# A fp32 gated attention and channel-mix block on 8 cores: order of small operations at the hand-over between the last attention steps and the output projection

### Which function is being tuned?

```python
def reference(x, ctx, g_xattn, g_ffn, Wq, Wk, Wv, Wo, W_r, W_k, W_v, mu_r, mu_k):   # x, ctx: (16, 512, 512) float32
    # 16 heads of 64; scores masked where |query - key| > 128
    x = x + tanh(g_xattn[0]) * (banded_attention(layernorm(x) @ Wq, ctx @ Wk, ctx @ Wv) @ Wo)
    y = layernorm(x)
    y_prev = concatenate([zeros, y[:, :-1, :]], axis=1)
    xr, xk = mu_r * y + (1 - mu_r) * y_prev, mu_k * y + (1 - mu_k) * y_prev
    x = x + tanh(g_ffn[0]) * (sigmoid(xr @ W_r) * (square(relu(xk @ W_k)) @ W_v))
    return x
```

### What does the change do?

1. SyncE: the doubling of k for step 15 is issued ahead of the loads of o5 and o6 and of the store of step 12's heads, which stood before it; those three follow it, with the load of heads tile (0, 2) between them.
2. The split of chunk o5 moves from step 14 to behind the first scores of step 15. By the rule that assigns loads to steps, the load of mk0 moves one step later too, behind a store and a load of heads.
3. Two low parts move from GpSimd to VectorE: chunk o4, and the two kept pairs of heads tile (0, 1), which get a semaphore of their own that the projection of that tile waits for. GpSimd keeps the six other pairs of that tile.
4. GpSimd makes the low parts of mr1 and mr2 once x's tiles of entry 0 are normalised, ahead of the first four shifts and no longer behind them.
5. For heads tile (1, 0) the early high and low part of the six far pairs, which stood ahead of the last step's lower-half copies, is taken back: far and kept pairs are done together at the tile's own unit.

The diff:

```diff
@@ -129,12 +129,12 @@
         v = [job("v", s % BATCHES, 1, t) for t in range(TILES)] if s in (PAIRS, PAIRS + 1) else []
         if s == LAST - 1:
             return ([turn[0], ka, score[0], turn[1], kb, score[1]] + early
-                    + [turn[2], ("heads", 0, 1), ("proj", 0, 0, 0), score[2]] + late + [value[0], score[3], value[1]])
+                    + [turn[2], ("heads", 0, 1), ("proj", 0, 0, 0), score[2], value[0], score[3], value[1]])
         heads = [("heads", 0, 0)] if s == LAST - 2 else []
         return ([turn[0], ka, score[0], turn[1], kb, score[1]] + v[0:1] + early + [turn[2]] + qa + [score[2]] + late
                 + qb + v[1:2] + [value[0], score[3]] + heads + v[2:3] + [value[1]] + v[3:4])
     if s == LAST:
-        return ([turn[0], score[0]] + early[0:1] + late[0:1]
+        return ([turn[0], score[0], split(*SPLITS[LAST - 1][1])] + early[0:1] + late[0:1]
                 + [("proj", 0, 1, 0), turn[1], score[1], ("proj", 0, 0, 1), turn[2], ("heads", 0, 2), score[2], ("proj", 0, 1, 1), value[0]]
                 + early[1:] + [score[3], ("proj", 0, 2, 0), ("heads", 0, 3), value[1]] + late[1:])
     return ([turn[0], ("proj", 0, 2, 1), turn[1]] + early + [("proj", 0, 3, 0), turn[2], ("norm", 0, 0), ("norm", 0, 1),
@@ -161,7 +161,7 @@
 
 BY_VECTOR = [c for n, c in enumerate(CHUNKS[:15]) if n not in (6, 8, 9, 10, 12)]
 VECTOR_IN_START = len(BY_VECTOR)
-BY_VECTOR += [("o", 6)]
+BY_VECTOR += [("o", 4), ("o", 6)]
 BY_POOL = [c for c in CHUNKS if c not in BY_VECTOR]
 HEADS_BY_POOL = [(0, 0), (0, 1)]
 WARM_UP = 5
@@ -342,7 +342,7 @@
 
         heads_loaded = [sem(f"heads_loaded{i}") for i in range(2)]
         heads_hi, proj_full, x1_ready = sem("heads_hi"), sem("proj_full"), sem("x1_ready")
-        heads_lo = sem("heads_lo")
+        heads_lo, second_kept_lo = sem("heads_lo"), sem("second_kept_lo")
         ln_step2, rstd_ready2, xn_ready = sem("ln_step2"), sem("rstd_ready2"), sem("xn_ready")
         xn_turned, xnT_ready = sem("xn_turned"), sem("xnT_ready")
         shift_ready, mix_ready, mix_hi, mix_lo = sem("shift_ready"), sem("mix_ready"), sem("mix_hi"), sem("mix_lo")
@@ -507,14 +507,19 @@
                 if s < LAST:
                     double_k(s + 1)
                 if s == LAST - 1:
+                    for c in loads.get(s, []):
+                        load_chunk(c)
                     load_heads(0, 2)
+                    store_heads(s - 2)
                 if s == LAST:
                     load_heads(0, 3)
                 if s + 2 <= LAST:
                     stack_q(s + 2)
                 if s == LAST - 2:
                     load_heads(0, 1)
-                if s <= LAST:
+                if s == LAST - 2:
+                    pass
+                elif s <= LAST:
                     for c in loads.get(s + 1, []):
                         load_chunk(c)
                     if s - 1 in SPILLED:
@@ -655,6 +660,8 @@
                 n = TILES * b + t
                 if half in (None, 0):
                     pe.wait_ge(heads_lo, n + 1)
+                    if n == 1:
+                        pe.wait_ge(second_kept_lo, 1)
                     if n >= 2:
                         pe.wait_ge(x1_ready, n - 1)
                     else:
@@ -825,7 +832,7 @@
                 act.wait_ge(pv_low, 2 * s + h + 1)
                 act.activation(low_half[h * HEAD:(h + 1) * HEAD, :], out_ps[h][HEAD:P, :], ACT.Copy).then_inc(pv_half, 1)
 
-            def heads_hi_far(b, t):
+            def heads_hi_part(b, t):
                 n = TILES * b + t
                 act.wait_ge(heads_loaded[t % 2], 16 * (n // 2 + 1))
                 if n >= 2:
@@ -833,15 +840,9 @@
                 else:
                     act.wait_ge(job_full, job_value(("q", LAST_OF_FIRST)))
                 act.activation(heads_p[:, t % 2, HI, 0:PAIRS - KEPT, :], heads_raw[:, t % 2, :, :], ACT.Copy).then_inc(heads_hi, 1)
-
-            def heads_hi_kept(b, t):
                 act.wait_ge(pv_done, 2 * (LAST_OF[b] + 1))
                 act.activation(heads_p[:, t % 2, HI, PAIRS - KEPT:, :], heads_kept[b][:, :, t * P:(t + 1) * P],
                                ACT.Copy).then_inc(heads_hi, 1)
-
-            def heads_hi_part(b, t):
-                heads_hi_far(b, t)
-                heads_hi_kept(b, t)
 
             def turned_xn(b, t):
                 act.wait_ge(xn_turned, TILES * b + t + 1)
@@ -880,11 +881,7 @@
                 elif kind == "turn":
                     turned_hi(*what)
                 elif kind == "values":
-                    if tuple(what) == (LAST, 0):
-                        heads_hi_far(1, 0)
                     lower_half(*what)
-                elif kind == "heads" and tuple(what) == (1, 0):
-                    heads_hi_kept(1, 0)
                 elif kind == "heads":
                     heads_hi_part(*what)
                 for s, i in EXPS_AFTER.get(n, []):
@@ -994,22 +991,20 @@
                 dve.tensor_tensor(heads_of(s)[h * HEAD:(h + 1) * HEAD, :], out_ps[h][0:HEAD, :], low_half[h * HEAD:(h + 1) * HEAD, :],
                                   ALU.add).then_inc(pv_done, 1)
 
-            def heads_lo_far(b, t):
+            def heads_lo_part(b, t):
                 dve.wait_ge(heads_hi, 2 * (TILES * b + t) + 1)
                 hi, lo = (heads_p[:, t % 2, a, :, :] for a in (HI, LO))
                 far = PAIRS - KEPT
                 dve.tensor_tensor(lo[:, 0:far, :], heads_raw[:, t % 2, :, :], hi[:, 0:far, :].bitcast(F32), ALU.subtract)
-
-            def heads_lo_kept(b, t):
-                hi, lo = (heads_p[:, t % 2, a, :, :] for a in (HI, LO))
-                far = PAIRS - KEPT
                 dve.wait_ge(heads_hi, 2 * (TILES * b + t + 1))
                 dve.tensor_tensor(lo[:, far:, :], heads_kept[b][:, :, t * P:(t + 1) * P], hi[:, far:, :].bitcast(F32),
                                   ALU.subtract).then_inc(heads_lo, 1)
 
-            def heads_lo_part(b, t):
-                heads_lo_far(b, t)
-                heads_lo_kept(b, t)
+            def second_tile_kept_lo():
+
+                dve.wait_ge(heads_hi, 4)
+                hi, lo = (heads_p[:, 1, a, PAIRS - KEPT:, :] for a in (HI, LO))
+                dve.tensor_tensor(lo, heads_kept[0][:, :, P:2 * P], hi.bitcast(F32), ALU.subtract).then_inc(second_kept_lo, 1)
 
             def residual(b, t):
                 n = TILES * b + t
@@ -1075,7 +1070,7 @@
             for h in range(2):
                 dve.memset(k_lo[of_head(1 - h), :, h, :].bitcast(F32), 0.0).then_inc(other_rows_zero, 1)
             for n, (kind, *what) in enumerate(PLAN):
-                if kind == "split" and what[0] in BY_VECTOR:
+                if kind == "split" and what[0] in BY_VECTOR and what[0] != ("o", 4):
                     chunk_lo(*what)
                 elif kind == "stats":
                     ln_stats(*what)
@@ -1087,10 +1082,6 @@
                     mask(*what)
                 elif kind == "turn":
                     turned_lo(*what)
-                elif kind == "values" and tuple(what) == (LAST, 0):
-                    heads_lo_far(1, 0)
-                elif kind == "heads" and tuple(what) == (1, 0):
-                    heads_lo_kept(1, 0)
                 elif kind == "heads" and tuple(what) not in HEADS_BY_POOL:
                     heads_lo_part(*what)
                 elif kind == "norm":
@@ -1104,6 +1095,10 @@
                     job_lo_part(job_of_bank)
                 for s, i in NORMS_AFTER.get(n, []):
                     invert(s, i)
+                if (kind, *what) == ("scores", LAST - 1, 2):
+                    chunk_lo(("o", 4))
+                elif (kind, *what) == ("values", LAST - 2, 1):
+                    second_tile_kept_lo()
             dve.wait_ge(tr_full, 6 * (LAST + 1))
             dve.memset(xnT[:, :, 0:1], 0.0).then_inc(small_done, 1)
             dve.wait_ge(small_loaded, 16 * 4)
@@ -1163,11 +1158,17 @@
                 hi, lo = chunk_parts(chunk)
                 pool.tensor_tensor(out=lo, in0=staged(chunk)[0], in1=hi.bitcast(F32), op=ALU.subtract).then_inc(split_by_pool, 1)
 
-            def heads_lo_part(b, t):
+            def heads_lo_far(b, t):
+                pool.wait_ge(heads_hi, 2 * (TILES * b + t) + 1)
+                hi, lo = (heads_p[:, t % 2, a, :, :] for a in (HI, LO))
+                far = PAIRS - KEPT
+                return pool.tensor_tensor(out=lo[:, 0:far, :], in0=heads_raw[:, t % 2, :, :], in1=hi[:, 0:far, :].bitcast(F32),
+                                          op=ALU.subtract)
+
+            def heads_lo_kept(b, t):
                 pool.wait_ge(heads_hi, 2 * (TILES * b + t + 1))
                 hi, lo = (heads_p[:, t % 2, a, :, :] for a in (HI, LO))
                 far = PAIRS - KEPT
-                pool.tensor_tensor(out=lo[:, 0:far, :], in0=heads_raw[:, t % 2, :, :], in1=hi[:, 0:far, :].bitcast(F32), op=ALU.subtract)
                 pool.tensor_tensor(out=lo[:, far:, :], in0=heads_kept[b][:, :, t * P:(t + 1) * P], in1=hi[:, far:, :].bitcast(F32),
```

(15 more changed lines are left out.)

### What did one profiled run look like?

The page is one execution under the profiler, slowest core; times in us unless marked ns, Lnnn a source line. Parts: engine busy times, 40 slices in busy tenths (PEclk is TensorE's granted clock), DMA queues, the critical chain, the costliest instruction groups (busy, mean ns, idle before and its releaser), DMA issues.

```text
span 382.6 us, 6233 instructions; the slowest of 8 cores (379.6 to 382.6 us)
## 1 busy us (share of the span) xinstructions
PE 370.9 (97%) x1974; PEld 316.9 (83%) x1974; DVE 278.4 (73%) x686; ACT 234.9 (61%) x563; POOL 157.7 (41%) x219
## 2 busy tenths in 40 slices
PE   6899999999999999999999999999999999999996
PEld 4577888998989988888889988877887778888885
DVE  4587868877887779556397778776877988589514
ACT  4344458888888886565478887984756334733410
POOL 1341324365446543413215654774643666151000
PEclk9899999999999999999999999999999999999999
DMA  7954534446554555233325455465075111002002
GB/s 168 332 133 108 132 90 111 108 100 180 167 146 109 159 166 164 55 86 84 83 70 131 116 154 179 105 173 178 27 205 183 34 50 27 2 0 82 29 0 110
DMA packets 29423, 43.40 MB, mean 113 GB/s; under 512 B 4176, under 2 KB 10576, under 8 KB 29392
## 3 DMA queue, kind: packets, MB, share of 16 engines
q1 hardware_dynamic: 29392, 43.01, 41.0%
HBM read 20.98 MB, written 5.24 MB: 69 GB/s over the span
## 4 chain that ended last, share of the span: by engine, by line
PE 83%; DVE 5%; DMA 4%; POOL 4%; ACT 1%; issue 1%; SPq 1%; DVEq 0%; POOLq 0%
PE job L580 22%; PE score L675 9%; PE out L649 8%; PE tr L626 8%; PE job L594 8%; PE out L675 8%; PE job L667 6%; PE score L612 5%; PE score L615 5%; DMA first_stage<-wv 2%; PE out L594 2%; DMA heads_raw<-heads 2%; DVE mixed L1048 1%; POOL probs L1183 1%; POOL wo_second_parts L1164 1%
## 5 line engine op out<-in xcount | busy, mean ns | idle before, releaser
L1183 POOL TENSOR_SCALAR probs<-probs,inv_sums 128x256 f32<-128x256 f32 (+1 forms) x128 | 67.8, 543 | 120.6 <-DVE inv_sums L980 120.6
L808 ACT ACTIVATE probs<-probs,neg_max 128x256 f32<-128x256 f32 (+1 forms) x128 | 70.8, 558 | 17.1 <-DVE neg_max L973 16.8
L986 DVE TENSOR_TENSOR pT<-tr,pT 128x512 fp32r<-128x512 f32 (+1 forms) x96 | 53.1, 594 | 9.6 <-ACT pT L820 8.2
L973 DVE CUSTOM_DVE_ANT_0 probs<-score,band 128x256 f32<-128x256 f32 (+1 forms) x128 | 57.1, 482 | 3.6 <-PE score L615 2.6
L580 PE MATMUL job<-ctxT,wqk 128*128 128x512 f32 x192 | 54.5, 421 | 1.7 <-ACT ctxT L794 0.7
L820 ACT ACTIVATE pT<-tr 128x512 fp32r<-128x512 f32 (+1 forms) x96 | 45.1, 520 | 15.1 <-PE tr L626 14.8
L580 PE MATMUL job<-xT,wqk 128*128 128x512 f32 x180 | 47.2, 399 | 0.0
L626 PE MATMUL tr<-ident,probs 128*128 128x128 f32 x320 | 43.4, 273 | 0.7 <-POOL probs L1183 0.7
L580 PEld LDWEIGHTS job<-ctxT,wqk 128*128 128x128 f32 x192 | 35.2, 196 | 9.6 <-ACT ctxT L794 1.2
L649 PE MATMUL out<-pT,v 128*128 128x256 f32 (+3 forms) x256 | 42.4, 308 | 0.0
L626 PEld LDWEIGHTS tr<-ident,probs 128*128 128x128 f32 x320 | 36.8, 141 | 3.8 <-issue 1.1
(11 more groups left out here) (135 smaller groups left out, 626.3 us busy)
## 6 DMA issues: line engine op xcount, KB each, us to landing
k_twice<-k_hi SPq DMA_DIRECT2D x64, 128.0 KB, 3.1
q_stack<-q_parts SPq DMA_DIRECT2D x64, 128.0 KB, 2.3
heads<-out_sb SPq DMA_DIRECT2D x12, 256.0 KB, 3.5
heads_raw<-heads SPq DMA_DIRECT2D x8, 384.0 KB, 4.2
ring<-wk SPq DMA_DIRECT2D x9, 256.0 KB, 3.4
ring<-wq SPq DMA_DIRECT2D x9, 256.0 KB, 3.0
x<-x SPq DMA_DIRECT2D x8, 256.0 KB, 8.2
ring<-wo SPq DMA_DIRECT2D x8, 256.0 KB, 3.3
```

Source lines behind the costliest of these rows:

```text
L808: act.activation(probs[:, h, score_span(i)], probs[:, h, score_span(i)], ACT.Exp, bias=neg_max[:, c:c + 1], scale=-1.0, accum_out=sums[:, ...
L973: nc.vector.tensor_tensor_reduce(out=probs[:, h, score_span(i)], in0=score_ps[h][:, 0:n], in1=band[:, at_key:at_key + n], scale=-(HEAD ** ...
L986: dve.tensor_tensor(pT[:, h, LO, first:first + n, :], tr_ps[h][:, 0:n * P].rearrange("p (n m) -> p n m", m=P), pT[:, h, HI, first:first + ...
L1183: pool.tensor_scalar(probs[:, h, score_span(i)], probs[:, h, score_span(i)], inv_sums[:, c:c + 1], 1.0, ALU.mult, ALU.mult).then_inc(norme ...
```

### What were the times without the change?

| | |
|---|---|
| time, median of 3 runs | 384.35 us (383.43 to 385.92) |
| profiled execution | 384.62 us, span of its slowest core 382.6 us (cores 379.6 to 382.6) |
| PE busy | 370.9 us (97% of the span) |
| VectorE (DVE) busy | 278.4 us (73%) |
| ScalarE (ACT) busy | 234.9 us (61%) |
| GpSimd (POOL) busy | 157.7 us (41%) |
| chain that ended last, by engine | PE 83%, DVE 5%, DMA 4%, POOL 4%, ACT 1%, issue 1%, SPq 1% |
| granted TensorE clock of the cores | 0.996 to 1.0 of full speed |

### What did the forecast say?

TensorE, busy for 97% of the span, was taken to bound the kernel. Savings of 0.7 + 0.3 + 0.4 + 0.5 = 1.9 us, plus perhaps 0.2 us, gave 384.35 - 2.05 = 382.3 us, range 380.6 to 384.2 us.

### Faster or slower?

The edit saved 0.61% of the run time.

The changed kernel takes 381.26 us (median of 9 runs) beside 383.33 us for the kernel before in the same job; the ratio is 0.9939 with a 95% interval of 0.9914 to 0.9963, so it is faster by 0.6%, some 2.3 us. The forecast was 382.3 us. Medians are over all runs; ratios, intervals and means over runs leave out slow runs, such as one of the nine here (419.4 us, with four cores at 400 to 418 us).

A forecast was written before the change was run, and what follows sets the result against it.

The forecast's parts named there:

- a small stall: Inside a projection row, for the last o chunk: removing the stall may add 0.2 us of gain.
- GpSimd's queue: Before step 14's normalising: about 3.3 us of low parts leave GpSimd's chain, so TensorE's 0.7 us wait goes.
- The doubling of k: Before step 15's first scores: issued first, the doubling starts about 1 us earlier, and the 0.3 us wait goes.
- Tile (1, 0): Before this tile's projection: last additions come earlier, far part later; 0.4 us of the 0.6 us wait saved.
- The mr parts: Before the first product with W_k: moved into GpSimd's idle time, they free VectorE enough for 0.5 us of 0.6 us.
- The ceiling of 2.2 us: From 225 us to the end: TensorE's waits sum to 2.2 us, and the gain is capped near those.
- The rival: mr parts delay first shifts by over 1 us, tile (1, 0)'s far part adds as much: 385.3 us; no separate chance.

### Why was the prediction right in its sum, and wrong in some of its steps?

The forecast was 382.3 us: 384.35 us less 0.7 us for TensorE's wait for the normalising of step 14, 0.3 us for the first scores of step 15, 0.4 us for the projection of tile (1, 0), 0.5 us for the first product with W_k, and 0.2 us for a small stall (this adds up to 2.1 us, of which 2.05 us were taken off). The kernel went from 383.33 to 381.26 us, by a ratio of 0.9939 (0.9914 to 0.9963), some 2.3 us.

The main cause has two parts. GpSimd is relieved of two low parts (chunk o4 and the kept pairs of tile (0, 1)), so that the chunk o7 is split earlier: with the doubling of k and o5 back in their old places, which leaves only this relief ahead of that point, TensorE's third transposes of step 14 came 1.32 us earlier than before on the median core. And the two mr parts no longer run beside the mixing: with just them put back, the second product with W_k came 1.01 us later. Moving o5 cost 0.27 us of this (with the doubling alone put back the third transposes stayed) and making the far pairs of tile (1, 0) late 0.30 us, which leaves 1.72 us on the median core, up to TensorE's last matmul. The rest, some 0.6 us of 2.3 us, is not on the median core.

That the sum came out is in part luck: 0.7 us too much for tile (1, 0) was made up by 0.5 us too little for the mr parts and by the 0.6 us beside the median core, which no step forecast.

- **GpSimd's queue.** The forecast gave 0.7 us for the normalising of step 14, which waited behind the kept part, o4 and o5, and 0.2 us for a stall inside a later projection. The normalising did come earlier, and with it the second transposes of step 14, by 0.86 us. The gain up to the third transposes was 1.05 us, close to the 1.2 us that the forecast summed here with the doubling, but the step named the wrong gate. TensorE was gated a second time right behind the normalising, by o7: with o4 alone back on GpSimd the second transposes came 0.24 us earlier than in the changed kernel, but the third came 0.52 us later, after waits for o6 and o7, and in three kernels (before, changed, o4 back) the third transposes start 2.23 to 2.24 us behind the end of o7's low part. The 0.2 us beside the sum stood for the gate that ruled. Two things bring o7 earlier: its load waits until o4 is split, and the queue of GpSimd ahead of it is shorter. Putting just the kept pairs back cost 0.1 us (one run): the two moves overlap, and single undoings do not add up. Both low parts back on GpSimd together were not run.
- **The doubling of k.** The forecast of 0.3 us was wrong as a gain. The scores do come 0.3 us earlier, but the projection behind them then waits 0.56 us for its low parts. With the doubling alone put back the median core was as fast (65.16 against 65.15 us to the second product with W_k, from the second half of k's projection for step 15 on). What the earlier doubling buys, in the profiles taken, is evenness: with it the scores come within 0.06 us on all eight cores, without it within 1.7 us, and one core of eight lost 0.57 us for good.
- **Tile (1, 0).** The forecast of 0.4 us had the wrong sign for most cores. The 0.6 us that the profile listed was on its slowest core, where the load of the heads took 5.9 us and held up ScalarE; another core waited 1.2 us, and the other six did not wait at all. In the changed kernel every core loses 0.30 us, as ScalarE and VectorE make the far part behind the last additions. With the far part early again the 0.30 us came back, and the time was the same within its interval (0.9936 against 0.9939).
- **The mr parts.** The mechanism was right and the size too small: 0.5 us forecast, 1.01 us measured by putting them back. The wait that the profile listed, 0.6 us, was read as the ceiling. But it counts from the modelled end of the row before, and the loss is read from start to start: a row of 12 matmuls is listed with 2.88 us, but the next row starts 2.72 us behind it where nothing waits. With the mr parts back the product started 3.55 us behind the row before it, so 0.83 us were lost where 0.66 us were listed. Another 0.15 us were lost inside the product.
- **The ceiling of 2.2 us.** The forecast capped the gain near the waits listed for one core, the slowest. The median core won 1.72 us, but the time is that of the slowest core of eight. Its span lay 1.77 us above the median core's before, on average over 24 later runs of that kernel (standard error 0.13), and 1.06 us after (0.25, 8 runs). The time that an execution takes beyond its slowest span was 2.00 us before and 1.79 us after, which nothing here explains. The profile of before shows two cores that the late load of the heads held up by 0.9 and 1.5 us; after, the same stretch is equal on all eight within 0.1 us. That this makes the 0.6 us is not shown: with the early far part put back no core was held up in the one profile taken, and part of the gap arises ahead of the change. The cores reach the second half of k's projection for step 15 within 2.2 us of each other in the profile of before and within 4.5 us in that of the changed kernel, whose slowest core is the one that got there last.
- **The rival.** The forecast feared that the mr parts would delay the first shifts by over 1 us. They did not: GpSimd stands idle for 0.46 us between the end of the two mr parts and the first shift, so the parts do not hold the shift up. The stretch from the projection of tile (1, 0) to the first product became 0.82 us shorter. The other half of that fear, the later far part of tile (1, 0), cost 0.30 us and not over 1 us.

What stays open is the worth of the doubling and of o5's place for the slowest core. With both put back the median core was faster than in the changed kernel in the one profile (64.89 against 65.15 us), but averaged over the runs its span was not shorter (378.75 against 378.64 us), and the time was 382.73 us (0.9971, interval 0.9946 to 0.9995, which overlaps with that of the changed kernel).

### What carries over to other kernels?

Read a listed wait on all cores before counting it: here the wait for tile (1, 0) on the slowest core was a late load, and six of eight cores did not have it. A change that makes transfers earlier or tolerates a late one may then help the slowest core where it gives the median core nothing; how much was not shown here. Read the size of a wait from start to start of the rows: 0.66 us listed were 0.83 us lost. When one wait is taken away, look which operand the next row on that engine needs, and when that one is ready; here the second gate, o7, was the one that ruled. Place an off-path operation of GpSimd with two inputs where VectorE has nothing of its own on the path, if there is such a place; here that was worth 1.01 us.

### What did the runs show of the hardware?

VectorE's operations on two inputs in SBUF took 2.1 to 3.3 times as long beside a low part on GpSimd, which also reads two: 1.40 us in place of 0.42 us (128x256), 1.78 us in place of 0.68 us, 1.59 us in place of 0.75 us and 1.68 us in place of 0.67 us (128x512). The ends fit a wait for GpSimd's operation rather than an even slowing: the 1.40 us end 0.29 us behind it in the changed kernel (256.78 and 256.49 us), and with o4 back on GpSimd the same operation, at 1.16 us, also ends 0.29 us behind it (252.56 and 252.27 us), and the 1.68 us end 0.55 us behind it (257.53 and 256.98 us). Each distance is 0.12 to 0.13 us less than the operation takes alone. GpSimd's two mr parts took 3.42 us beside the mixing and 2.53 us away from it. An operation of VectorE that takes one of its inputs from PSUM kept its time (two of them in 1.28 us): on core 6 of the changed kernel, while GpSimd normalised from 256.48 to 257.79 us, and on core 3 with o4 back on GpSimd, where GpSimd made the low part of o7, with two inputs, from 257.27 to 258.67 us:

```profile
256.70 1.28 DVE L983 TENSOR_TENSOR pT<-tr,pT 128x512 fp32r<-128x512 f32 x2
...
257.71 1.29 DVE L983 TENSOR_TENSOR pT<-tr,pT 128x512 fp32r<-128x512 f32 x2 [0.18 <-ACT pT L827]
```

The Trainium skill, page "SBUF — State Buffer", section "Who interferes with whom", says that a VectorE instruction with two SBUF inputs contends with a GpSimd instruction that reads SBUF, and one with at most one such input, outside the two-port modes, does not; by that rule, the traces here agree in all these rows.

A load of the same heads took from under 4 us (core 1) to 6.5 us (core 0) to land in the kernel before, in one execution and beside the same loads around it.
